# Attention outputs taken by ScalarE, scaled and added to x by GpSimd, in a fused attention and expert kernel

**Profiler page.** One profiled execution on the slowest core, in us unless ns is written; L12 is line 12 of the kernel. 1 busy time (PEld: TensorE's weight loads), 2 busy tenths in 40 slices (PEclk: granted clock), 3 DMA queues, 4 the chain that ended last, 5 costly groups with the idle time before them and its releaser, 6 DMA issues. The chain is left out here.

```text
span 844.4 us, 16274 instructions
## 1 busy us (share of the span) xinstructions
PE 731.9 (87%) x5776; PEld 356.6 (42%) x5776; DVE 535.2 (63%) x858; ACT 444.3 (53%) x853; POOL 441.4 (52%) x416
## 2 busy tenths in 40 slices
PE   2457999999999999999946998969999999999995
PEld 1221232222222322222214665636666666666662
DVE  8978999999999999999645575422332332333222
ACT  3534888888888888888843331202333333333321
POOL 5646998999899999998400006521222222222220
PEclk9999999999999999999987999979999999999999
DMA  7584454544445554444346115752444445444327
GB/s 249 153 240 138 131 154 137 143 136 136 129 133 139 139 153 131 149 136 122 100 137 225 50 51 215 248 178 53 87 76 92 86 76 96 81 79 98 76 39 248
DMA packets 86171, 110.55 MB, mean 131 GB/s; under 512 B 42072, under 2 KB 53912, under 8 KB 86032
## 3 DMA queue, kind: packets, MB, share of 16 engines
q1 hardware_dynamic: 67856, 59.50, 25.4%
q0 software_dynamic: 17664, 49.77, 22.0%
q10 hardware_dynamic: 576, 0.26, 0.1%
HBM read 63.60 MB, written 49.17 MB: 134 GB/s over the span
## 5 line engine op out<-in xcount | busy, mean ns | idle before, releaser
L438 DVE TENSOR_REDUCE nmax<-psM 128x2 f32<-128x1024 f32 x256 | 300.8, 1219 | 22.9 <-PE psM L324 22.7
L533 ACT ACTIVATE pr<-psS 128x512 f32<-128x512 f32 x512 | 276.2, 592 | 68.9 <-PE psS L347 66.5
L358 PE MATMUL psO<-pr,va 128*32 128x256 f32 x2048 | 164.3, 393 | 9.0 <-ACT ot L549 8.2
L851 POOL DMA_INDIRECT sum_scratch<-yo,num x39 | 60.7, 1558 | 206.1 <-ACT yo L1026 189.2
L913 PE MATMUL psH<-W,xh 128*128 (+1 forms) x440 | 137.9, 320 | 3.6 <-issue 2.2
L913 PE MATMUL psU<-W,xh 128*128 (+1 forms) x440 | 138.1, 321 | 0.0
L324 PE MATMUL psM<-ks,qs 48*128 48x512 f16 x512 | 107.6, 401 | 27.6 <-DVE ob L452 20.1
L1090 DVE SCALAR_TENSOR_TENSOR gg<-psU,gg 128x352 f32<-128x352 f32 x55 | 28.8, 524 | 145.5 <-ACT gg L1008 145.5
L1008 ACT ACTIVATE gg<-psH 128x352 f32<-128x352 f32 x55 | 25.5, 464 | 169.1 <-PE psU L913 169.1
L347 PE MATMUL psS<-qs,ks 49*128 49x512 f16 x512 | 105.8, 387 | 0.0
L939 PE MATMUL psY<-W,gh 128*128 (+1 forms) x330 | 98.3, 379 | 6.4 <-issue 2.8
(11 more groups left out here) (138 smaller groups left out, 859.6 us busy)
## 6 DMA issues: line engine op xcount, KB each, us to landing
wst<-in_L_ffn_w_dram POOLq DMA_DIRECT2D x32, 352.0 KB, 3.7
slots_in_scratch<-zrow POOLq DMA_DIRECT2D x32, 322.5 KB, 4.7
xt<-slots_in_scratch SPq DMA_DIRECT2D x39, 258.0 KB, 3.0
q_scratch<-W SPq DMA_DIRECT2D x24, 256.0 KB
qs<-q_scratch SPq DMA_DIRECT2D x64, 96.0 KB, 2.6
xr<-sum_scratch SPq DMA_DIRECT2D x19, 256.0 KB, 5.1
W<-in_x_dram SPq DMA_DIRECT2D x16, 256.0 KB, 8.3
ob<-in_x_dram SPq DMA_DIRECT2D x32, 128.0 KB, 2.9
```

The lines of the kernel that those rows point to most:

```text
L358: last = nc.tensor.matmul(psO[32 * g:32 * g + 32, cols], va[:, u // UN * ST + t, k * VW:k * VW + 32], pr[:, t % 2, g, cols], start=(t == 0 ...
L438: nc.vector.tensor_reduce(to, psM[:, at % 2], AX.X, ALU.max, negate=True).then_inc(s_mfree, 1)
L533: nc.scalar.activation(pr[:, t % 2, g], psS[at % 3][:], ACT.Exp, scale=SCALE / Q_SCALE).then_inc(s_sfree, 1)
L851: nc.gpsimd.indirect_dma_start(out=sum_d, out_offset=bass.IndirectOffsetOnAxis(ap=num[:, r % 4].bitcast(U32), axis=0), in_=yo[:, (K_ROUTED ...
```

**Timings so far.**

| what | value |
|---|---|
| median of 3 runs | 845.95 us (842.56 to 846.1) |
| the profiled execution's own time | 846.13 us |
| its span | 844.4 us |
| busy: TensorE (PE) | 731.9 us, 87% of the span |
| busy: VectorE (DVE) | 535.2 us, 63% |
| busy: ScalarE (ACT) | 444.3 us, 53% |
| busy: GpSimd (POOL) | 441.4 us, 52% |
| mean granted TensorE clock | 0.976 of full speed |

**Task.**

```python
x = x + _L0_xattn_ref(_layernorm(x, axis=-1), ctx_512, ctx_512)
x = x + _L0_ffn_ref(_layernorm(x, axis=-1), ...)

# attention: scores, softmax over the 512 context rows, weighted sum of the values
scores = jnp.einsum('bkgsd,bktd->bkgst', qh, kh) * scale
attn = jax.nn.softmax(scores, axis=-1) / DROPOUT
out = jnp.einsum('bkgst,bktd->bkgsd', attn, vh)
# feed-forward: two of eight experts a row by sigmoid scores, and a shared expert
h = jnp.einsum('td,edh->eth', xt, w1)
u = jnp.einsum('td,edh->eth', xt, w3)
y = jnp.einsum('eth,ehd->etd', jax.nn.silu(h) * u, w2)
```

**Modification.** ScalarE copies each turned unit, sums included, from the psM bank to one buffer in SBUF (on) and so gives the bank back; a separate count (s_ofree) tells TensorE. VectorE keeps only the reciprocal of the sums. GpSimd scales the copy and adds it to ob, between its weight pieces: unit u after piece 9 + 2u, and those that are left after the last piece. ScalarE's copy of a unit waits until GpSimd has added the unit before (s_ob). The slots are cleared by 16 transfers of half rows, one every third piece, in place of 32 of quarter rows, one every second. The buffers move to memory that other stages use.

```diff
+            def wait_bank(engine, at):
+                if at < 2:
+                    return
+                if m_key[at - 2][0] == "max":
+                    engine.wait_ge(s_mfree, max_at[m_key[at - 2]])
+                else:
+                    engine.wait_ge(s_ofree, m_key[at - 2][1] + 1)
...
                     def store(u):
-                        sp.wait_ge(s_mfree, m_at["out", u] + 1)
+                        sp.wait_ge(s_ob, u + 1)
...
                     # VectorE
-                    def normalise(u):
-                        at = m_at["out", u]
-                        dve.wait_ge(s_mready, at + 1)
-                        o = psM[:, at % 2, 0].rearrange("p (t g c) -> p t g c", t=ST, g=G)
-                        to = ob[:, u % 2].rearrange("p t (g d) -> p t g d", g=G)
-                        nc.vector.reciprocal(rec[:], o[:, :, :, HD]).then_inc(s_rec, 1)
-                        dve.wait_ge(s_rec, u + 1)
-                        nc.vector.tensor_tensor(o[:, :, :, 0:HD], o[:, :, :, 0:HD],
-                                                rec[:].unsqueeze(3).to_broadcast([P, ST, G, HD]),
-                                                ALU.mult).then_inc(s_scaled, 1)
-                        dve.wait_ge(s_scaled, u + 1)
-                        dve.wait_ge(s_x[u % 2], 16 * (u // 2 + 1))
-                        nc.vector.tensor_tensor(to, to, o[:, :, :, 0:HD], ALU.add).then_inc(s_mfree, 1)
+                    def invert_sums(u):
+                        dve.wait_ge(s_ofree, u + 1)
+                        if u:
+                            dve.wait_ge(s_scaled, u)
+                        nc.vector.reciprocal(rec[:], on[:, :, :, HD]).then_inc(s_rec, 1)
...
-                                if t == 2 and h == 0 and u:
-                                    normalise(u - 1)
+                                if t == 3 and h == 0 and u:
+                                    invert_sums(u - 1)
...
                     # ScalarE
+                    def take_out(u):
+                        at = m_at["out", u]
+                        act.wait_ge(s_mready, at + 1)
+                        if u:
+                            act.wait_ge(s_ob, u)
+                        o = psM[:, at % 2, 0].rearrange("p (t g c) -> p t g c", t=ST, g=G)
+                        nc.scalar.activation(on, o[:, :, :, 0:VW], ACT.Copy).then_inc(s_ofree, 1)
...
+                            if t == 2 and u:
+                                take_out(u - 1)
                     copy_out(UNITS - 1)
+                    take_out(UNITS - 1)
...
                     # GpSimd
                     PIECES = 7 * (E + 1)
+                    LEAD = 9
...
                     def fill(f):
-                        e, c = divmod(f, 4)
+                        c, e = divmod(f, E)
...
+                    def normalise(u):
+                        pool.wait_ge(s_rec, u + 1)
+                        o = on[:, :, :, 0:HD]
+                        nc.gpsimd.tensor_tensor(o, o, rec[:].unsqueeze(3).to_broadcast([P, ST, G, HD]),
+                                                ALU.mult).then_inc(s_scaled, 1)
+                        pool.wait_ge(s_scaled, u + 1)
+                        pool.wait_ge(s_x[u % 2], 16 * (u // 2 + 1))
+                        to = ob[:, u % 2].rearrange("p t (g d) -> p t g d", g=G)
+                        nc.gpsimd.tensor_tensor(to, to, o, ALU.add).then_inc(s_ob, 1)
...
                     for p in range(PIECES):
                         split(p)
                         if p + 2 < PIECES:
                             fetch(p + 2)
-                        if p % 2 == 0:
-                            fill(p // 2)
+                        if p % 3 == 0 and p // 3 < 2 * E:
+                            fill(p // 3)
+                        if p >= LEAD and (p - LEAD) % 2 == 0:
+                            normalise((p - LEAD) // 2)
+                    for u in range((PIECES - 1 - LEAD) // 2 + 1, UNITS):
+                        normalise(u)
```

More of the change, by code:

```diff
@@ L107, in xattn_ffn_kernel @@
         W2 = sb(whole, "W2", [P, E + 1, HC, 2, D], F16)
+        yo = sb(whole, "yo", [P, 2, D], F32)
         mv2 = sb(whole, "mv2", [P, NT, 2], F32)
@@ L129, in xattn_ffn_kernel @@
             stage = early(1, B * NPART * BLK * S, F16).rearrange("p (b a k s) -> p b a k s", b=B, a=NPART, k=BLK)
-            identh = sb(st, "identh", [P, P], F16)
+            identh = early(0, P, F16)
             bst = sb(st, "bst", [P, 4, 6], F32)
@@ L148, in xattn_ffn_kernel @@
             w_scale = sb(st, "w_scale", [P, 1], F32)
-            zrow = sb(st, "zrow", [P, 2, ROW // 4], F32)
-            ob = sb(st, "ob", [P, 2, ST, G * HD], F32)
+            zrow = sb(st, "zrow", [P, ROW // 2], F32)
+            flat_yo = yo[:].rearrange("p i d -> p (i d)")
+            on = flat_yo[:, D:D + ST * G * VW].rearrange("p (t g c) -> p t g c", t=ST, g=G)
+            ob = flat_yo[:, 0:2 * ST * G * HD].rearrange("p (i t c) -> p i t c", i=2, t=ST)
             gwf = ot[:, 0:DC * E].rearrange("p (c e) -> p c e", e=E)
@@ L176, in xattn_ffn_kernel @@
             s_pre = [sem(st, f"b_pre{i}") for i in range(3)]
-            s_pv, s_ocopy, s_rec, s_scaled = (sem(st, f"b_{n}") for n in ("pv", "ocopy", "rec", "scaled"))
+            s_pv, s_ocopy, s_ofree, s_rec, s_scaled, s_ob = (
+                sem(st, f"b_{n}") for n in ("pv", "ocopy", "ofree", "rec", "scaled", "ob"))
             s_w = [sem(st, f"b_w{i}") for i in range(2)]
@@ L212, in xattn_ffn_kernel @@
             m_item("out", UNITS - 1)
+            m_key = {at: key for key, at in m_at.items()}
+            max_at, read = {}, 0
+            for at in range(len(m_at)):
+                if m_key[at][0] == "max":
+                    read += 1
+                    max_at[m_key[at]] = read
+            def wait_bank(engine, at):
[5 more added lines that the diff above has]
+                    engine.wait_ge(s_ofree, m_key[at - 2][1] + 1)
             def rows_of(h):
@@ L319, in max_scores @@
                             pe.wait_ge(s_load[n], LOADS * (u // NSLOT + 1))
-                        if at >= 2:
-                            pe.wait_ge(s_mfree, at - 1)
+                        wait_bank(pe, at)
                         for i in range(2):
@@ L328, in turn_max @@
                         at = s_at["row", u]
-                        pe.wait_ge(s_mfree, m_at["max", u, ST - 1, HALF - 1] + 1)
+                        pe.wait_ge(s_mfree, max_at["max", u, ST - 1, HALF - 1])
                         if at >= 3:
@@ L495, in _ @@
                                     maximum(u + 2, t, h)
-                                if t == 2 and h == 0 and u:
-                                    normalise(u - 1)
+                                if t == 3 and h == 0 and u:
+                                    invert_sums(u - 1)
                                 if u >= UNITS - 2 and h == 0 and t % 3 == 0:
                                     stats_pre(6 * (u - UNITS + 2) + t)
-                    normalise(UNITS - 1)
+                    invert_sums(UNITS - 1)
                 @block.scalar
@@ L601, in _ @@
                     nc.gpsimd.memset(w_scale[:], W_SCALE).then_inc(s_zero, 1)
-                    cq = ROW // 4
+                    half = ROW // 2
                     pool.wait_ge(s_zero, 2)
-                    nc.gpsimd.iota(zrow[:, 1, D + 1 - 3 * cq:D + 2 - 3 * cq], [[0, 1]], base=S + N, channel_multiplier=1,
-                                   allow_small_or_imprecise_dtypes=True).then_inc(s_zero, 1)
-                    pool.wait_ge(s_zero, 3)
                     PIECES = 7 * (E + 1)
+                    LEAD = 9
                     def piece(p):
@@ L642, in fill @@
                     def fill(f):
-                        e, c = divmod(f, 4)
+                        c, e = divmod(f, E)
                         share = SHARE * P
-                        pool.dma_start(xs_d[N + e * share:N + (e + 1) * share, c * cq:(c + 1) * cq].rearrange("(t p) c -> p t c", p=P),
-                                       zrow[:, c // 3].unsqueeze(1).to_broadcast([P, SHARE, cq])).then_inc(s_zd, 16)
+                        if f == E:
+                            pool.wait_ge(s_zd, 16 * (4 + E))
+                            nc.gpsimd.iota(zrow[:, D + 1 - half:D + 2 - half], [[0, 1]], base=S + N, channel_multiplier=1,
+                                           allow_small_or_imprecise_dtypes=True).then_inc(s_zero, 1)
+                            pool.wait_ge(s_zero, 3)
+                        pool.dma_start(xs_d[N + e * share:N + (e + 1) * share, c * half:(c + 1) * half]
+                                       .rearrange("(t p) c -> p t c", p=P),
+                                       zrow[:].unsqueeze(1).to_broadcast([P, SHARE, half])).then_inc(s_zd, 16)
+                    def normalise(u):
[7 more added lines that the diff above has]
+                        nc.gpsimd.tensor_tensor(to, to, o, ALU.add).then_inc(s_ob, 1)
```

(9 more changed lines are left out.)

**Forecast.** VectorE and ScalarE were taken to share the bound of attention before, GpSimd's fixed order after. Unit 26 added at about 442 us plus a 42 us tail ends attention near 484, 43 us later: 889 us, range 874 to 905.

**Outcome.** New time over old: 1.0437, so slower.

| | before | after |
|---|---|---|
| median | 845.33 us | 883.18 us (878.55 to 885.54) |
| ratio | | 1.0437, 95% interval 1.0407 to 1.0466 |
| span of the profiled execution | 844.4 us | 876.8 us |
| attention ends at | 440.7 us | 476.5 us |

The change makes the kernel slower by 4.4%. In the profiled executions attention ends 35.7 us later; the expert stage behind it takes 400.3 us instead of 403.7, for a reason that stays open. The profiled execution of the kernel after was the fastest of its four (878.55 us), so its span shows less of the loss than the medians do.

The account below looks back on a forecast made before the run.

Parts of the forecast that it names:

- The sum: Attention on GpSimd: 73.1 us plus 307 of pieces, 14.4 of fills and 27 additions put unit 26's addition at about 442.
- The stand at unit 1: In attention, ScalarE's copy of unit 1 waits until unit 0 is added behind piece 9, stopping ScalarE some 23 us.
- The cost of an addition on GpSimd: Two operations of 0.5 to 1.1 us each on GpSimd, with hand-overs, were estimated at 1.75 us per unit.
- The pace by GpSimd: In attention, after the stand at unit 1, every unit costs two weight pieces on GpSimd, besides additions and fills.
- The wait that carries it, ScalarE's for the single buffer: With one buffer, ScalarE's copy of a unit must wait until GpSimd has added the unit before.
- The tail: Unit 27 is copied only behind unit 26's addition at about 442 us; the last four units take about 42 us.
- Two operations fewer on VectorE and a score bank that is free earlier: Per attention unit, two VectorE operations of 0.42 us go and TensorE's bank frees earlier: 11.27 us becomes perhaps 10.4.
- The strongest way to the other side: GpSimd's pieces run about a sixth faster without VectorE's additions, so GpSimd keeps up: about 840 us; chance of faster 0.03.

**Why the prediction was right on the time, and where its steps were off.**

The main cause: GpSimd, whose order is fixed, took over work that attention waits for, while its own weight pieces already filled the attention stage. That cost twice. The first unit's addition stood behind ten pieces, so ScalarE stood for 24.46 us; and from there on units could on average repeat only as fast as two pieces and an addition on GpSimd, 11.58 us, where attention alone repeats in 10.55 and repeated in 11.27 before. Two runs show it. With the additions begun behind piece 3 instead of piece 9 the stand was gone and the kernel took 859.1 us; with the middle one of the three operations of each piece left out units repeated in 10.55 us, and it took 844.12.

- **The sum.** In the kernel after, the copy of unit 1 starts 23.7 us later than VectorE's reciprocal of that unit did before (127.55 against 103.89), and the copy of unit 27 35.5 us later (432.53 against 396.99, the row below), so the 26 units between them added 11.9. Of these some 8 are GpSimd's pace, and some 4 the distance by which attention trailed GpSimd at unit 27. The end of attention is 35.7 us later (476.5 against 440.7), so the last four units added nothing. The profiled kernel lost 32.4 us, since its expert stage was 3.4 us shorter, the medians 37.9; the prediction said 43 and 889 us, and 883.18 came.

```profile
396.99 0.26 DVE L445 RECIPROCAL rec<-psM 128x16 f32<-128x16 f32 x1
```

- **The stand at unit 1, forecast at some 23 us: right, with a miscount that did not show.** Piece 9 was to end at about 126.4 us, with one fill fewer ahead of it. Two fewer stand there, and GpSimd began 1.1 us earlier, so it ended at 124.28; but a fetch and a fill stand between the piece and the addition, which started at 126.07.
- **The cost of an addition on GpSimd, estimated at 1.75 us: the term that was mis-sized.** It took 1.35 us, from 126.07 to the next piece at 127.42. The estimate lay between the share of a long operation, 0.5, and a copy in runs of 16 elements, 1.1; the operations took 0.63 and 0.68 us, near the lower end. Over 27 additions that is 10.8 us, and the addition of unit 26 ended at 428.65 us, not at 442.
- **The pace by GpSimd: right. The wait that carries it, ScalarE's for the single buffer: mostly wrong.** Behind the first stand ScalarE waited 1.1 us in all for the buffer. Attention was held by the row of maxima of the next unit, which stands on SyncE's queue behind the store that waits for GpSimd: 17.4 us in 13 times. With two buffers the kernel still took 882.29 us; with each store one unit later the wait went back to the buffer, the copies still came every 11.71 us, and the kernel took 877.97. The Trainium skill, "TensorE: Matmul & The Clock Gate", section "What's actually happening", says that the clock is throttled by default and that activity releases it. The trace agrees: a granted clock of 0.50 behind a row wait of 2.46 us, and 1.00 again from 307 to 323 us. The pace was the same at a mean clock of 0.94 and, with each store one unit later, of 0.96.
- **The tail: the addition of unit 26 did not hold unit 27, and the last units were longer than forecast.** Unit 27 was forecast to be copied as soon as unit 26 was added. It was copied 4 us after that, since attention was behind by then, and from there to the end it took 43.9 us, not 42. The forecast end of attention, 484 us, was 7 us late: unit 26 was added 13 us earlier than forecast, and 4 and 2 us of the tail went the other way. That these misses partly cancel is luck.
- **Two operations fewer on VectorE and a score bank that is free earlier, forecast at perhaps 10.4 us a unit: near.** Units that nothing holds repeat every 10.55 us. With the middle operation of each piece left out (and with it a third of GpSimd's work on them), all units from the third on did so, and the kernel took 844.12 us even with a stand of 12.3 us at the start. With the two operations back on VectorE, in the copied buffer, and GpSimd out of pieces a unit took 10.9 us; by that the bank gives some 0.4 of the 0.7 us, and the operations the rest.
- **The strongest way to the other side, pieces that run a sixth faster with VectorE's additions gone: it did not happen.** The three operations of a piece took 1229, 1225 and 1365 ns on average, against 1236, 1230 and 1367 before.

What the change removes from VectorE has its value, but it could not be had by leaving the work there and keeping the copy: with VectorE scaling and adding in the copied buffer the kernel took 909.25 us. There these operations took 0.99 and 1.55 us on average beside GpSimd's pieces instead of 0.42, which is a part of that loss; how the rest divides stays open.

**What to carry to other kernels.**

An engine that runs background work has room only where its program has it: before giving it a step that others wait for, write down when its order reaches that step for the first time, and what one turn of its order costs against one turn of the loop. Here some 10 us of pieces, 1.35 for an addition and a share of the fills made a turn of 11.58, which did not fit into 10.55, and the first turn came 35 us late. A wait that another engine then shows is where the hold comes out, not its cause: a second buffer or a store moved back changed where the wait showed, and the stand or the pace stayed.

**What the runs showed that was not expected.**

VectorE's operation on 128x256 elements with both inputs in SBUF took 0.42 us beside an idle GpSimd, and from 0.42 to 3.61 us beside GpSimd's pieces. With one input in PSUM, as in the kernel before, it took 0.42 to 0.43 us beside the same pieces. So the place of an operand decided whether a busy GpSimd cost VectorE anything. The longest ones waited through two operations of GpSimd and not one: an addition that started 0.53 us ahead of the first ended 0.30 us behind the second.
